# Layer 0 of a conditioned two-layer transformer: q and k split straight from PSUM in pairs of blocks, operand stacks loaded in two halves of eight heads, prologue reordered

### What does this kernel compute?

```python
tp = gelu(time_emb) @ Wt + bt
scale, shift = split(tp, 2, axis=-1)
h = layer_norm(x, ln1_g, ln1_b) * (1.0 + scale[:, None, :]) + shift[:, None, :]
qkv = (h @ Wqkv).reshape(B, L, 3, H, hd)
scores = einsum('bhqd,bhkd->bhqk', q, k) / sqrt(hd)
scores = scores - torus_dist[:, None, :, :] * torus_scale[None, :, None, None]
scores = where(pad, NEG_INF, scores)
attn = softmax(scores, axis=-1)
x = x + (attn @ v) @ Wout
x = x + (gelu(layer_norm(x, ln2_g, ln2_b) @ W1 + b1) @ W2 + b2)
```

### What was edited?

The split: q's scale is multiplied into the q columns of the weights once; ScalarE rounds the high part straight from PSUM, VectorE subtracts it from PSUM, and VectorE, no longer GpSimd, takes the low part. The blocks go in the order 0, 2, 1, 3, so that the first two hold q and k of heads 0 to 7. Each half (eight heads) is stored when its two blocks are split and then loaded by 12 transfers of half the size; head 0 waits for the first half, head 8 for the second. The mask row comes first and has its own semaphore. The split's buffers move from the probabilities' ring to three slots of the transposed probabilities, which are filled only once the store is done. TensorE's wait for the feed-forward result moves from before the scores to the first transpose after them.

The prologue: ScalarE waits for the conditioning vector alone; the 1-row fill of `q_stack` moves from VectorE to GpSimd; the second layer's part of the conditioning is computed after the first normalisation; the transfers that the feed-forward block and later sequences need are issued behind the first sequence's stacks. The semaphores named `turn` become one.

```diff
-        split0 = [ring[:, r * RB // 2:(r + 1) * RB // 2].bitcast(bf16)
-                  .rearrange("p (m l) -> p m l", m=4) for r in range(3)]
-        rest0 = ring[:, 2 * RB:3 * RB].rearrange("p (m l) -> p m l", m=4)
+        split0 = [part.bitcast(bf16).rearrange("p (m l) -> p m l", m=4)
+                  for part in (probsT0[4][:, 0:RB // 2], probsT0[4][:, RB // 2:RB], probsT0[5][:, 0:RB // 2])]
+        rest0 = probsT0[3].rearrange("p (m l) -> p m l", m=4)
+        SPLIT_SLOT = 3
...
             def score(t, q):
                 n = b * H + t
+                if q == 0 and n == 0:
+                    nc.tensor.wait_ge(s_const, 4)
+                if q == 0 and t == 0:
+                    nc.tensor.wait_ge(a.pen, (b + 1) * 16)
+                if q == 0 and t % HQ == 0:
+                    nc.tensor.wait_ge(a.stack[t // HQ], (b + 1) * STACK0)
                 if n > 0:
...
             def turn_probs(t, kt):
                 n = b * H + t
+                if t == 0 and kt == 0 and b > 0:
+                    nc.tensor.wait_ge(ff["x"], b * QT)
...
-            if n >= SLOTS0:
-                eng.wait_ge(a.pv, (n - SLOTS0) // 4 * QT + kt + 1)
+            if t >= SLOTS0:
+                eng.wait_ge(a.pv, (b * GROUPS + (t - SLOTS0) // 4) * QT + kt + 1)
+            elif t >= SPLIT_SLOT:
+                eng.wait_ge(f0["stored"], (b + 1) * 96)
             eng.wait_ge(a.t, n * QT + kt + 1)
             _, r, src = turning_bank(b, "probs", t, kt)
-            dst = probsT0[n % SLOTS0][:, kt * L:(kt + 1) * L]
+            dst = probsT0[t % SLOTS0][:, kt * L:(kt + 1) * L]
             if eng is nc.scalar:
...
+        M_ORDER = (0, 2, 1, 3)
+        QUARTERS = 2
+        HQ = H // QUARTERS
 
         def proj0_pe(b):
             a = at[0]
             nc.tensor.wait_ge(ln[0].hT, (b + 1) * C)
-            for m in range(4):
+            for m in M_ORDER:
                 for c in range(C):
                     mm = nc.tensor.matmul(PS[:, m, :], wqkv0[:, c, m * P:(m + 1) * P], hT[:, c, :],
                                           start=(c == 0), stop=(c == C - 1))
                 mm.then_inc(a.qk, 1)
+            if b == 0:
+                nc.tensor.wait_ge(cond_vec, 5 * C)
             for q in range(QT):
                 for c in range(C):
                     mm = nc.tensor.matmul(PS[:, 4 + q, 0:D], hT[:, c, q * P:(q + 1) * P],
                                           wqkv0[:, c, 2 * D:3 * D], start=(c == 0), stop=(c == C - 1))
                 mm.then_inc(a.v, 1)
 
-        def proj0_high_act(b):
-            for m in range(4):
-                nc.scalar.wait_ge(f0["f"], b * 4 + m + 1)
-                nc.scalar.activation(split0[0][:, m, :], rest0[:, m, :], ACT.Copy).then_inc(f0["hi"], 1)
-
-        def proj0_rest_act(b):
+        def proj0_act(b):
             a = at[0]
-            for m in range(4):
-                nc.scalar.wait_ge(f0["r"], b * 4 + m + 1)
+
+            def middle(i):
+                m = M_ORDER[i]
+                nc.scalar.wait_ge(f0["r"], b * 4 + i + 1)
                 nc.scalar.activation(split0[1][:, m, :], rest0[:, m, :], ACT.Copy).then_inc(f0["mid"], 1)
+
+            for i, m in enumerate(M_ORDER):
+                nc.scalar.wait_ge(a.qk, b * 4 + i + 1)
+                nc.scalar.activation(split0[0][:, m, :], PS[:, m, :], ACT.Copy).then_inc(f0["hi"], 1)
+                if i >= 1:
+                    middle(i - 1)
+            middle(3)
+            nc.scalar.wait_ge(s_const, 3)
             for q in range(QT):
                 nc.scalar.wait_ge(a.v, b * QT + q + 1)
                 nc.scalar.activation(vaug[:, q, :, 0:HD0], PS[:, 4 + q, 0:D].rearrange("p (h d) -> p h d", h=H), ACT.Copy)\
                     .then_inc(a.vs, 1)
 
         def proj0_dve(b):
-            a = at[0]
-            for m in range(4):
-                nc.vector.wait_ge(a.qk, b * 4 + m + 1)
-                nc.vector.tensor_scalar(rest0[:, m, :], PS[:, m, :], (HD0 ** -0.5 if m < 2 else 1.0), None,
-                                        ALU.mult).then_inc(f0["f"], 1)
-                nc.vector.wait_ge(f0["hi"], b * 4 + m + 1)
-                nc.vector.tensor_tensor(rest0[:, m, :], rest0[:, m, :], split0[0][:, m, :],
+
+            def lowest(i):
+                m = M_ORDER[i]
+                nc.vector.wait_ge(f0["mid"], b * 4 + i + 1)
+                nc.vector.tensor_tensor(split0[2][:, m, :], rest0[:, m, :], split0[1][:, m, :],
+                                        ALU.subtract).then_inc(f0["lo"], 1)
+
+            for i, m in enumerate(M_ORDER):
+                nc.vector.wait_ge(f0["hi"], b * 4 + i + 1)
+                nc.vector.tensor_tensor(rest0[:, m, :], PS[:, m, :], split0[0][:, m, :],
                                         ALU.subtract).then_inc(f0["r"], 1)
-
-        def proj0_pool(b):
-            for m in range(4):
-                nc.gpsimd.wait_ge(f0["mid"], b * 4 + m + 1)
-                nc.gpsimd.tensor_tensor(split0[2][:, m, :], rest0[:, m, :], split0[1][:, m, :],
-                                        ALU.subtract).then_inc(f0["lo"], 1)
+                if i >= 1:
+                    lowest(i - 1)
+            lowest(3)
 
         Q_PARTS, K_PARTS = (0, 0, 1, 1, 0, 2), (0, 1, 0, 1, 2, 0)
 
         def stacks0_sp(b):
             a = at[0]
-            for part, s in enumerate(("hi", "mid", "lo")):
-                hold(nc.sync, "sp", f0[s], (b + 1) * 4)
-                nc.sync.dma_start(qk_parts[part].rearrange("(m p) l -> p m l", p=P), split0[part])\
-                    .then_inc(f0["stored"], 16)
-            hold(nc.sync, "sp", f0["stored"], (b + 1) * 48)
-            for r in range(6):
-                for stack, parts, base in ((q_stack, Q_PARTS, 0), (k_stack, K_PARTS, 2 * P)):
-                    nc.sync.dma_start(stack[r * HD0:(r + 1) * HD0, :, :],
-                                      qk_parts[parts[r], base:base + 2 * P, :].rearrange("(h d) l -> d h l", d=HD0))\
-                        .then_inc(a.stack, 16)
+            if b > 0:
+                nc.sync.wait_ge(a.s, b * H * QT)
             nc.sync.dma_start(k_stack[6 * HD0:6 * HD0 + 1, :, :],
-                              pen_rows[:, bass.ds(b * L, L)].unsqueeze(1).broadcast_to([1, H, L])).then_inc(a.stack, 16)
-
-        STACK0 = 13 * 16
+                              pen_rows[:, b * L:(b + 1) * L].unsqueeze(1).broadcast_to([1, H, L])).then_inc(a.pen, 16)
+            for half in range(2):
+                rows_ = qk_parts.rearrange("s (w m p) l -> s p m w l", p=P, m=2)[:, :, half]
+                for part, s in enumerate(("hi", "mid", "lo")):
+                    nc.sync.wait_ge(f0[s], b * 4 + 2 * half + 2)
+                    nc.sync.dma_start(rows_[part], split0[part][:, half::2, :]).then_inc(f0["stored"], 16)
+                nc.sync.wait_ge(f0["stored"], b * 96 + (half + 1) * 48)
+                for qr in (half,):
+                    some = slice(qr * HQ, (qr + 1) * HQ)
+                    for r in range(6):
+                        for stack, parts, base in ((q_stack, Q_PARTS, 0), (k_stack, K_PARTS, 2 * P)):
+                            at_row = base + qr * HQ * HD0
+                            nc.sync.dma_start(stack[r * HD0:(r + 1) * HD0, some, :],
+                                              qk_parts[parts[r], at_row:at_row + HQ * HD0, :]
+                                              .rearrange("(h d) l -> d h l", d=HD0)).then_inc(a.stack[qr], 16)
+
+        STACK0 = 12 * 16
...
-            sp.dma_start(condT[:, :, :], t["condT"].rearrange("(c p) b -> p c b", p=P)).then_inc(s_vec, 16)
-            sp.dma_start(wt, t["L0_cond_Wt"].rearrange("(c p) n -> p c n", p=P)).then_inc(s_vec, 16)
-            sp.dma_start(wada, t["L1_cond_W_ada"].rearrange("(c p) n -> p c n", p=P)).then_inc(s_vec, 16)
-            sp.dma_start(cols[:, :], t["cols"]).then_inc(s_vec, 16)
+            sp.dma_start(condT[:, :, :], t["condT"].rearrange("(c p) b -> p c b", p=P)).then_inc(s_cond, 16)
             x_tiles = t["x"].rearrange("b (q p) d -> p (b q) d", p=P)
             sp.dma_start(x[:, 0:QT, :], x_tiles[:, 0:QT, :]).then_inc(s_vec, 16)
+            sp.dma_start(wt, t["L0_cond_Wt"].rearrange("(c p) n -> p c n", p=P)).then_inc(s_vec, 16)
+            sp.dma_start(cols[:, :], t["cols"]).then_inc(s_vec, 16)
+            sp.dma_start(mask_u8[:, :], t["mask_BxS_bf1"].rearrange("(a b) l -> a (b l)", a=1)).then_inc(s_mask, 16)
+            sp.dma_start(wada, t["L1_cond_W_ada"].rearrange("(c p) n -> p c n", p=P)).then_inc(s_vec, 16)
             sp.dma_start(wqkv0, t["L0_cond_Wqkv"].rearrange("(c p) n -> p c n", p=P)).then_inc(s_wq0, 16)
-            sp.dma_start(mask_u8[:, :], t["mask_BxS_bf1"].rearrange("(a b) l -> a (b l)", a=1)).then_inc(s_mask, 16)
-            sp.dma_start(b2b[:, :], t["L0_cond_b2"].partition_broadcast(P)).then_inc(s_w0, 16)
-            sp.dma_start(tscale[:, :], t["L0_cond_torus_scale"].partition_broadcast(P)).then_inc(s_w0, 16)
```

(109 more changed lines are left out.)

### Where does the old version spend its time?

The page is one execution under the profiler, slowest core; times in us unless marked ns, Lnnn a source line. Parts: engine busy times, 40 slices in busy tenths (PEclk is TensorE's granted clock), DMA queues, the critical chain, the costliest instruction groups (busy, mean ns, idle before and its releaser), DMA issues.

```text
span 1515.3 us, 21500 instructions
## 1 busy us (share of the span) xinstructions
PE 1268.1 (84%) x6360; PEld 762.4 (50%) x6360; DVE 870.7 (57%) x1869; ACT 747.6 (49%) x1530; POOL 329.2 (22%) x332
## 2 busy tenths in 40 slices
PE   5099979879896978889997999979999899517996
PEld 3065546545564635445553556535565354405885
DVE  5097269429726944666555773757638665473430
ACT  2096459429536922567344772556725675002221
POOL 1152234214223300401123110321104110002232
PEclk9599989989998989999998999989999999757999
DMA  6900530180062030620009000180004500502552
GB/s 208 110 1 1 91 36 2 42 84 1 1 100 26 1 113 0 117 51 0 1 1 194 1 0 0 34 161 0 0 0 81 114 0 1 180 0 78 146 161 62
DMA packets 70396, 83.40 MB, mean 55 GB/s; under 512 B 4450, under 2 KB 65714, under 8 KB 69940
## 3 DMA queue, kind: packets, MB, share of 16 engines
q1 hardware_dynamic: 66804, 76.18, 24.7%
q0 software_dynamic: 3520, 6.37, 1.9%
HBM read 44.71 MB, written 12.65 MB: 38 GB/s over the span
## 4 chain that ended last, share of the span: by engine, by line
PE 65%; DVE 13%; issue 9%; ACT 5%; DMA 4%; SPq 2%; POOL 1%; DVEq 0%; ACTq 0%; POOLq 0%
PE PS L429 8%; PE PS L413 8%; PE PS L925 6%; DVE ring L730 4%; PE PS L781 4%; PE PS L869 4%; PE PS L1273 4%; PE PS L606 4%; PE PS L401 4%; PE PS L875 4%; PE PS L1255 4%; PE PS L403 3%; PE PS L618 3%; PE PS L913 2%; PE PS L801 2%
## 5 line engine op out<-in xcount | busy, mean ns | idle before, releaser
L688 ACT ACTIVATE ring<-ring,negmax 128x512 f32<-128x512 f32 x256 | 170.8, 716 | 123.8 <-DVE negmax L730 122.6
L482 ACT ACTIVATE ring<-PS,negmax 128x512 f32<-128x512 f32 x256 | 174.2, 686 | 74.9 <-DVE negmax L509 70.6
L730 DVE CUSTOM_DVE_ANT_0 ring<-PS,kl_stack 128x512 f32<-128x512 f32 x256 | 161.6, 686 | 70.4 <-PE PS L595 69.4
L509 DVE TENSOR_REDUCE negmax<-PS 128x1 f32<-128x512 f32 x256 | 164.2, 683 | 53.5 <-PE PS L403 36.4
L766 POOL TENSOR_SCALAR kl_stack<-vals,tscale 128x2048 f32<-128x2048 f32 x64 | 126.5, 1977 | 230.3 <-DVE negmax L730 230.3
L606 PEld LDWEIGHTS PS<-ident,ring 128*128 128x128 f32 x1024 | 119.5, 146 | 60.3 <-issue 31.4
L606 PE MATMUL PS<-ident,ring 128*128 128x128 f32 x1024 | 142.4, 285 | 8.3 <-ACT ring L688 4.3
L413 PEld LDWEIGHTS PS<-ident,ring 128*128 128x128 f32 x1024 | 115.0, 142 | 65.8 <-issue 48.3
L413 PE MATMUL PS<-ident,ring 128*128 128x128 f32 x1024 | 138.8, 279 | 0.9 <-ACT ring L482 0.2
L595 PE MATMUL PS<-k_stack,q_stack 97*128 97x512 bf16 x256 | 79.1, 419 | 66.2 <-DMA k_stack<-pen_rows 37.2
L401 PE MATMUL PS<-k_stack,q_stack 128*128 (+1 forms) x256 | 103.1, 403 | 34.9 <-DMA kl_stack<-ring 20.6
(11 more groups left out here) (172 smaller groups left out, 2263.1 us busy)
## 6 DMA issues: line engine op xcount, KB each, us to landing
q_stack<-ring SPq DMA_DIRECT2D x16, 512.0 KB, 8.6
k_stack<-ring SPq DMA_DIRECT2D x32, 256.0 KB, 7.4
kl_stack<-ring SPq DMA_DIRECT2D x32, 256.0 KB, 8.4
qk_parts<-ring SPq DMA_DIRECT2D x12, 512.0 KB, 2.9
q_stack<-qk_parts SPq DMA_DIRECT2D x24, 256.0 KB, 14.1
k_stack<-qk_parts SPq DMA_DIRECT2D x24, 256.0 KB, 15.8
q_stack<-in_L_cond_fc1s SPq DMA_DIRECT2D x4, 1024.0 KB, 5.0
q_stack<-in_L_cond_fc2s SPq DMA_DIRECT2D x4, 1024.0 KB, 8.2
```

The costliest lines, as they stand in the source:

```text
L482: nc.scalar.activation(p, PS[:, q, :], ACT.Exp, bias=negmax[:, s.slot % 2, q:q + 1], scale=1.0, accum_out=rsum[:, s.slot, q:q + 1]).then_i ...
L509: nc.vector.tensor_reduce(negmax[:, par, q:q + 1], PS[:, q, :], AX.X, ALU.max, negate=True).then_inc(a.mx, 1)
L688: nc.scalar.activation(p, p, ACT.Exp, bias=negmax[:, n % 2, q:q + 1], scale=-1.0).then_inc(a.ex, 1)
L730: nc.vector.tensor_tensor_reduce(probs[par][:, q * L:(q + 1) * L], PS[:, q, :], bias_ring[:, par * RB + q * L:par * RB + (q + 1) * L], -1. ...
```

### How long did it take before?

| | |
|---|---|
| time, median of 3 runs | 1520.21 us (1519.93 to 1523.32) |
| the profiled execution's own time | 1517.26 us |
| its span in the trace | 1515.3 us |
| mean granted TensorE clock | 0.926 |
| busy: TensorE, VectorE, ScalarE, GpSimd | 84%, 57%, 49%, 22% |

### What happened to the run time?

The edit saved 3.1% of the run time.

| | before | after |
|---|---|---|
| time, median | 1520.07 us (4 runs) | 1472.27 us (1470.26 to 1474.20, 4 runs) |
| ratio of the two, 95% interval | | 0.9689 (0.9658 to 0.9719) |
| the profiled execution's own time | 1517.26 us | 1474.20 us |
| its span | 1515.3 us | 1472.4 us |
| mean granted TensorE clock | 0.926 | 0.938 |

A forecast was written before the change was run, and what follows sets the result against it. The prediction took the loading of the stacks, not an engine, as the bound. About 26 us in the prologue plus 27.6 at the boundaries made about 54, so 1520.2 becomes 1466 us, expected range 1458 to 1478.

The forecast's parts named there:

- Half the bytes in half the time: Prologue: the first half of the stacks holds half the bytes, so about 15.3 us of loading instead of 30.57.
- The split 6.5 us earlier: Prologue: the first half's low part is stored about 10 us after the projections began, against 16.5 before; 6.5 us saved.
- The conditioning 4 us earlier: Prologue: conditioning no longer waits for the fill that held ScalarE until 9.84 us; 4 us saved.
- a sum of 26 for the prologue: Prologue: 15.3 us from loading, 6.5 from the split and 4 from the conditioning, about 26 us saved.
- All of the boundaries' 27.6 us: Three later boundaries: the first half arrives some 21 us earlier, more than the 9 us of waiting, so all 27.6 us go.
- the work moved to VectorE costs nothing: Split: the work moved to VectorE lies beside the projections and should add no time.
- The second half in time for head 8: Attention: the second half is needed only at head 8, about 32 us after head 0, and should come in time.
- The strongest way to the other side: Loads: a half takes 30 us, 24 transfers delay head 8 about 15 us in four sequences; about 1526 us; slower had 0.03.
- both of its large terms: The prologue's saving of about 26 us and the three later boundaries' saving of 27.6 us.

### Why was the prediction right, and which of its terms were off?

- **The main cause.** The kernel became 47.8 us faster (1520.07 to 1472.27 us) because TensorE waits less for the operand stacks. In the profiled runs its wait before the first score of the first sequence fell from 37.22 to 14.54 us, so that this score came at 53.75 us instead of 73.33, and the idle times of 9.29, 9.81 and 9.90 us before the first score of the three later sequences vanished; all but half a microsecond of each was the wait for the stacks, the rest that for the feed-forward result, which now comes later and was not tested alone. With the loads of all heads put back into one piece the kernel took 1495.76 us: the halves are worth 23.5 us, 18.4 of them in the prologue.

- **Half the bytes in half the time: right.** The prediction took 15.3 us for the first half's loads instead of 30.57. They took 15.57. In these loads the transfers were limited by bytes, not by their number, so cutting the first piece in two costs nothing.

- **The split 6.5 us earlier: right in kind, too small.** From the start of the projections to the first load it took 10.97 us instead of 19.60, 8.63 less: the first half's low parts were ready 7.74 us sooner (at 36.00 us, 8.79 after the projections began), and the rest is a store that landed sooner. This early part is worth little beside the halves. With the low parts back on GpSimd, where they delay its bias for the heads, both stores held until all four blocks are split, and the halves kept, the kernel took 1461.49 us. With the early split, and GpSimd's bias made to wait for the end of the split by a semaphore, it took 1460.80 us (1457.19 to 1466.35), which the spread of its runs doesn't tell apart.

- **The conditioning 4 us earlier: wrong in sign.** The prediction took the fill of the stack's one row, which held ScalarE, as a wait to be removed. ScalarE did start at 1.09 us instead of 9.84, but the projections started at 27.21 us instead of 23.16. The fill moved to GpSimd, where it lies beside VectorE's four normalising operations, and GpSimd's first two bias operations follow at once. VectorE's four operations took 11.30 us instead of 1.38. With the fill moved ahead of them and the bias behind the split, they took 1.39 us, the projections started at 18.56, and the kernel took 1454.75 us. This step, which gave the moved fill no price, is an error of 8 us in a sum of 26 for the prologue; the earlier split made up 2 of them, and 19.6 were left.

- **All of the boundaries' 27.6 us: the waits went, but 8 us came back.** The prediction counted on all 27.6 us that the chain of waits shows between one sequence's feed-forward block and the next one's first score. These and 1.4 us of waiting for the feed-forward result went, 29.0 in all, but the three periods between first scores became only 21.0 us shorter. The prediction said that the work moved to VectorE costs nothing; it was what left GpSimd that cost. GpSimd, free of the low parts, started the next sequence's bias at once, beside VectorE's second normalisation, which took 4.69 us instead of 1.38. Most of that hides behind TensorE's projections: the feed-forward block began 13.56 us after them instead of 12.62, so 0.94 us at each of three boundaries, 2.8 in all. With the bias held until the split is done it is 12.62 again. The other part is TensorE's clock: the same 16 matmuls of the output projection took 6.75 and 5.25 us at the first two boundaries instead of 3.69 (together 4.6 us), and the feed-forward block's first half 15.71 instead of 14.02 once (1.7 us). These three make 9.1 us; some 1.1 are made up by a first attention half a microsecond shorter and by first scores that begin 0.16 us before the feed-forward block ends. The clock's 6.3 us belong to this one trace. In the other traces too some of these projections take 5 to 6.8 us and some 3.69: one of four before the change and with the semaphores alone merged, two to four of four in the six traces with the change or a variant of it. Whether the change causes them is not shown.

- **How VectorE is held up.** In the prologue one of the four operations took 7.09 us beside the fill of 6.92, one 0.39 between two GpSimd operations, and two 1.98 and 2.06 beside one bias operation each. The Trainium skill, page "SBUF — State Buffer", section "Who interferes with whom", states that a VectorE `tensor_scalar` in a two-port mode and a GpSimd instruction exclude each other for a whole instruction, and that the second fully blocks. The traces agree: 11.30 us with GpSimd beside it, 1.39 with GpSimd moved away. In which mode the operations ran no trace here shows. The same page of the Trainium skill says in the section "SBUF: two separate sides" that transfers can't slow an engine. The traces agree here too: before the change the four operations took 1.38 us with the DMA engines busy all the time, after it 11.30 us with them at 9%.

- **The second half in time for head 8: right.** The only wait for a stack in the first sequence is the one before head 0. The second half's loads were issued from 55.35 us, just after the first score, and had landed at 71.55; head 8's first score began at 83.79 us.

- **The strongest way to the other side did not come.** It was that small transfers take as long as large ones, which would have given 1526 us. The half loads took 15.57 us against 30.57.

- **The sum.** Predicted 54 us, measured 47.8 by the medians. The two profiled runs differ by less, 42.9 us by their spans: the one before was faster than its median, and the one after was the slowest of its four. In them the prologue gave 19.6 us, the three periods 21.0, the end of the first layer lost 1.8 (the output projection again, 5.39 against 3.71 us), and the second layer, whose code is the same, was 4.2 shorter (923.05 against 927.22). That last item is not explained: the merged semaphore alone, put into the kernel before, left the time at 1521.18 us and the second layer at 929.9. So the mechanism was right and both of its large terms came out 6 to 7 us too high; the total still fell into the range because that was 20 us wide, and with some luck, for the second layer gave 4 us that nobody had forecast.

- **Which parts did nothing, and which are untested.** With the transfers of later weights put ahead of the stacks again the kernel took 1471.96 us: moving them behind brought nothing. The separate mask row, the later wait for the feed-forward result and ScalarE's earlier start were not undone by themselves.

### What carries over to other kernels?

When an engine waits for a transfer that brings everything for a long stage, load what the first items need first: it costs nothing while the transfers are limited by bytes, as they were here, and it shortens the prologue, where nothing else can hide them. Where work is taken from GpSimd, look at what GpSimd does next and what VectorE does at that moment: an operation that nobody waits for (here a bias needed 40 us later, and a fill) can hold up one that the chain hangs on, and a wait that puts it later is worth more than the engine's free time (11.5 us here by the medians, of which the shorter waits explain about 5; 17.5 with the fill moved too).

### What did the runs show of the hardware that I had not expected?

Four VectorE operations of 128x256 fp32, SBUF to SBUF, took 11.30 us beside GpSimd's fill of a single partition and two bias operations, and 1.38 us alone. A fill that writes one partition of 128 holds VectorE as a full one does: one operation took 7.09 us beside the fill of one partition (6.92 us), and with that fill moved ahead another took 1.70 us instead of 0.17 beside a fill of all 128 partitions (1.81 us).

TensorE's clock fell in different places for like work. The windows before the output projection and over it, before the change:

```profile
137.00:146.00 9.00, 6.91 (x56) 3.47 (x56) 3.54 (x10) 2.71 (x6) 0.00 (x0) 1.00 0.00 0
146.40:150.20 3.80, 3.78 (x19) 3.34 (x20) 2.62 (x11) 0.00 (x0) 1.02 (x1) 1.00 0.00 0
```

and after it:

```profile
117.00:126.00 9.00, 6.91 (x56) 3.47 (x56) 3.56 (x9) 2.70 (x6) 0.00 (x0) 0.98 0.01 2
126.30:133.10 6.80, 6.77 (x18) 5.44 (x19) 2.90 (x10) 0.00 (x0) 1.03 (x1) 0.54 0.00 0
```

In both TensorE was busy 6.91 us of the 9 before; in one the clock stayed at its upper level (2.4 GHz), in the other it stood mostly at the lower (1.2 GHz) for the projection. What decides it no run here shows. After a long idle stretch it fell each time: in the kernel before, the first 10 us after the 9 us waits ran at a granted clock of 0.53, 0.56 and 0.67; after the change, without the waits, at 0.83; with GpSimd's bias held until the split is done, at 1.00, 1.00 and 0.83. The attentions that began at 1.00 took 71.8 us from the first score to the output projection, those that began at 0.53 to 0.83 took 72.3 to 73.1, in no order among them. The sum of the waits in the prediction doesn't hold this. I take it for the reason why the delayed bias brought more than the 6 us that the waits promised; no run here tests that by itself.
